# A fused layer kernel: three groups of matmul operands take other places in SBUF

**Trace summary.** One profiled execution on the slowest core, in us unless ns is written; L12 is line 12 of the kernel. 1 busy time (PEld: TensorE's weight loads), 2 busy tenths in 40 slices (PEclk: granted clock), 3 DMA queues, 4 the chain that ended last, 5 costly groups with the idle time before them and its releaser, 6 DMA issues.

```text
span 2032.9 us, 46801 instructions
## 1 busy us (share of the span) xinstructions
PE 1999.6 (98%) x17508; PEld 1972.9 (97%) x17508; DVE 1576.4 (78%) x4242; ACT 1260.2 (62%) x2495; POOL 68.4 (3%) x104
## 2 busy tenths in 40 slices
PE   7999999999999999999999999999999999999998
PEld 7999999999999999999999999999999999999998
DVE  7787778877778877787877788777788777878777
ACT  5665656665656666566656566665566665666564
POOL 0000000000000000000000000000000000000000
PEclk9999999999999999999999999999999999999999
DMA  8000000000000000000000000000000000000000
GB/s 295 7 12 12 12 7 6 12 12 11 12 1 11 12 12 12 11 1 12 11 12 12 7 6 12 12 11 12 1 11 12 12 12 12 1 12 11 12 7 7
DMA packets 23360, 34.22 MB, mean 17 GB/s; under 512 B 2945, under 2 KB 19713, under 8 KB 23186
## 3 DMA queue, kind: packets, MB, share of 16 engines
q1 hardware_dynamic: 23186, 31.46, 4.6%
HBM read 23.07 MB, written 8.39 MB: 15 GB/s over the span
## 4 chain that ended last, share of the span: by engine, by line
PE 61%; DVE 15%; ACT 12%; issue 11%; SPq 1%; DVEq 0%; DMA 0%; ACTq 0%; POOLq 0%; POOL 0%
PE fb L363 39%; PE ab L363 19%; ACT raw L784 4%; ACT L777 2%; DVE raw L934 2%; ACT hid0h L702 1%; DVE work L1039 1%; DVE work L1038 1%; DVE att L1010 1%; ACT hid1h L702 1%; DVE v L993 1%; DVE hid1l L837 1%; DVE small L985 1%; DVE small L983 1%; DVE small L1008 1%
## 5 line engine op out<-in xcount | busy, mean ns | idle before, releaser
L363 PE MATMUL fb<-hid1h,wwhole 128*128 128x256 f32 x2048 | 486.2, 282 | 17.0 <-DVE hid1l L837 16.2
L363 PE MATMUL fb<-hid1l,wwhole 128*128 128x256 f32 x2048 | 477.0, 278 | 0.0
L363 PE MATMUL fb<-hid0l,wwhole 128*128 128x256 f32 x2048 | 471.5, 278 | 0.0
L363 PE MATMUL fb<-hid0h,wwhole 128*128 128x256 f32 x2048 | 471.4, 278 | 0.0
L363 PEld LDWEIGHTS fb<-hid1h,wwhole 128*128 128x128 f32 x2048 | 385.4, 188 | 26.3 <-ACT hid1h L702 19.8
L363 PEld LDWEIGHTS fb<-hid1l,wwhole 128*128 128x128 f32 x2048 | 385.6, 188 | 0.0
L363 PEld LDWEIGHTS fb<-hid0l,wwhole 128*128 128x128 f32 x2048 | 385.3, 188 | 0.0
L363 PEld LDWEIGHTS fb<-hid0h,wwhole 128*128 128x128 f32 x2048 | 385.3, 188 | 0.0
L784 ACT ACTIVATE raw<-fb,sh_s 128x256 f32<-128x256 f32 x512 | 213.1, 467 | 197.8 <-PE fb L363 196.8
L363 PE MATMUL fb<-xnth,wwhole 128*128 128x256 f32 x1024 | 237.5, 276 | 0.0
L363 PE MATMUL fb<-xntl,wwhole 128*128 128x256 f32 x1024 | 237.3, 276 | 0.0
(11 more groups left out here) (210 smaller groups left out, 4638.1 us busy)
## 6 DMA issues: line engine op xcount, KB each, us to landing
xin<-x SPq DMA_DIRECT2D x32, 256.0 KB, 2.7
out<-xin SPq DMA_DIRECT2D x32, 256.0 KB, 2.2
stage_more<-stage_w SPq DMA_DIRECT2D x6, 512.0 KB, 7.2
sgate<-stage_w SPq DMA_DIRECT2D x4, 512.0 KB, 4.8
shift<-stage_w SPq DMA_DIRECT2D x4, 512.0 KB, 5.6
v<-stage_w SPq DMA_DIRECT2D x4, 512.0 KB, 5.8
raw<-stage_w SPq DMA_DIRECT2D x3, 512.0 KB, 6.0
mixed<-stage_w SPq DMA_DIRECT2D x3, 512.0 KB, 8.4
```

What stands on the lines that cost most here:

```text
L363: mm = pe.matmul(o, a, b, start=start and i == 0, stop=stop and i == len(pairs) - 1)
```

**Old kernel.**

- median of 3 runs: 2035.2 us (2034.15 to 2038.66)
- the profiled execution's own time: 2034.73 us
- its span in the trace: 2032.9 us
- PE matmul busy: 1999.6 us, 98%
- weight load (PEld) busy: 1972.9 us, 97%
- VectorE busy: 1576.4 us, 78%
- ScalarE busy: 1260.2 us, 62%
- share of the chain that ended last on PE: 61%
- granted TensorE clock, mean: 0.999

**Task.**

```python
xn = layernorm(x)
# attention, per sequence
u     = xn @ up_w.T                                   # 256 -> 512
shift = silu(causal_conv4(u))
q, k  = shift @ q_w.T, shift @ k_w.T                  # 512 -> 64
v     = sigmoid(u @ ig_w1.T @ ig_w2.T + ig_b2) * u
g     = softplus(shift @ g_w.T + g_b); tau = sigmoid(shift @ tau_w.T + tau_b)
kn    = k / norm(k) * g ** tau
o     = gla_chunk_scan(q * 64 ** -0.5, kn, v, -g * tau) + shift * residual_weight
xg    = o * silu(xn @ gate_w.T)
attn  = (xg * rsqrt(mean(xg * xg) + 1e-5) * norm_weight) @ down_w.T   # 512 -> 256
# feed-forward
h = silu(xn @ w1.T * s1) * (xn @ w2.T * s2)           # 256 -> 1024
h = gelu(h @ h1.T * sh1)                              # 1024 -> 1024
h = gelu(h @ h2.T * sh2)                              # 1024 -> 1024
ffn = h @ w3.T * s3                                   # 1024 -> 256
out = x + attn + ffn
```

**Change tried.**

`hid2h` and `hid2l` (the input of `w3`) are new names for `hid0`'s memory 64 bytes further on, and `xgh` and `xgl` (v, then the gated output) for `parth`'s and `partl`'s memory 64 bytes further on; 64 bytes are left free behind each pair. The weights of `w3` and `down` leave `wwhole`, `whi` and `wlo` for arrays at `lie_off(7)`. So in `w3` and `down` the loaded operand goes from 7 to 0 blocks and the moving one from 0 to 7. In the attention's output v goes from 7 to 0 and the scores stay at 7; `stateh` and `statel` go to 0, `kdq` (with the queries) stays at 7. Small arrays move before `hid1`, and `sgate`, `zs`, `v`, `small`, `work` and `att` begin 64 bytes later than before. No instruction is added or taken away, and no wait is changed.

```diff
--- before.py
+++ after.py
@@ -94,6 +94,14 @@
         def at_same_place(name, shape, dt, place):
             return nc.alloc_sbuf_tensor_at(name, shape, dt, offset=place)
 
+        def whole(name):
+
+            return w3whole[:, int(name[2:]), :] if name[:2] == "w3" else wwhole[:, WHOLE[name], :]
+
+        def split(name):
+
+            return (downh[:], downl[:]) if name == "down" else (whi[:, SPLIT[name], :], wlo[:, SPLIT[name], :])
+
         def next_place():
             return -(-nc.sbuf_base // 32) * 32
 
@@ -104,9 +112,9 @@
                 sb(f"gap{next_place()}", [P, gap // 4])
 
         wwhole_place = next_place()
-        wwhole = sb("wwhole", [P, len(WHOLE), STAGE], F32R)
-        whi = sb("whi", [P, len(SPLIT), STAGE], F32R)
-        wlo = sb("wlo", [P, len(SPLIT), STAGE], F32R)
+        wwhole = sb("wwhole", [P, len(WHOLE) - 2, STAGE], F32R)
+        whi = sb("whi", [P, len(SPLIT) - 1, STAGE], F32R)
+        wlo = sb("wlo", [P, len(SPLIT) - 1, STAGE], F32R)
         combh = sb("combh", [P, HB, R], F32R)
         combl = sb("combl", [P, HB, R], F32R)
         ig1w = sb("ig1w", [P, DB, R])
@@ -133,10 +141,25 @@
         general = sb("general", [1, 1], mybir.dt.int32)
 
 
+        lie_off(7)
+        w3whole = sb("w3whole", [P, 2, STAGE], F32R)
+        downh, downl = sb("downh", [P, STAGE], F32R), sb("downl", [P, STAGE], F32R)
         xin = sb("xin", [P, HALVES, NC, H])
         lie_off(7)
         xnth, xntl = sb("xnth", [P, HB, N], F32R), sb("xntl", [P, HB, N], F32R)
+        hid0_place = next_place()
         hid0h, hid0l = sb("hid0h", [P, FB, N], F32R), sb("hid0l", [P, FB, N], F32R)
+        behind_hid0 = sb("behind_hid0", [P, 16])
+        hid2h = at_same_place("hid2h", [P, FB, N], F32R, hid0_place + 64)
+        hid2l = at_same_place("hid2l", [P, FB, N], F32R, hid0_place + 4 * FB * N + 64)
+        stats = sb("stats", [P, NC, 6])
+        mv = sb("mv", [P, NC, 2])
+        varp, rstd = sb("varp", [P, NC]), sb("rstd", [P, NC])
+        ssk, rkn = sb("ssk", [P, NC]), sb("rkn", [P, NC])
+        msq, rms = sb("msq", [P, NC]), sb("rms", [P, NC])
+        nbt, later_k, earlier_q = sb("nbt", [P, 1]), sb("later_k", [P, 1]), sb("earlier_q", [P, 1])
+        qk_sum = sb("qk_sum", [P, NC])
+        lie_off(7)
         hid1_place = next_place()
         hid1h, hid1l = sb("hid1h", [P, FB, N], F32R), sb("hid1l", [P, FB, N], F32R)
         stage_more = at_same_place("stage_more", [P, 2, STAGE], F32, hid1_place)
@@ -150,7 +173,11 @@
         xbuf = sb("xbuf", [P, DB, W - 1 + N])
         shift = sb("shift", [P, DB, N])
         lie_off(7)
+        part_place = next_place()
         parth, partl = sb("parth", [P, DB, N], F32R), sb("partl", [P, DB, N], F32R)
+        behind_part = sb("behind_part", [P, 16])
+        xgh = at_same_place("xgh", [P, DB, N], F32R, part_place + 64)
+        xgl = at_same_place("xgl", [P, DB, N], F32R, part_place + 4 * DB * N + 64)
         sgate = sb("sgate", [P, DB, N])
 
         zs = sb("zs", [ZK, N], F32R)
@@ -167,18 +194,13 @@
         xn = work[:, DB * N:DB * N + NC * H].rearrange("p (c h) -> p c h", c=NC)
         sqsum = work[:, DB * N + NC * H:]
         att = sb("att", [P, NC, CH])
+        lie_off(7)
         atth, attl = sb("atth", [P, 3, CH], F32R), sb("attl", [P, 3, CH], F32R)
+        kdq = sb("kdq", [P, 2, N], F32R)
+        lie_off(0)
         stateh, statel = sb("stateh", [P, DI], F32R), sb("statel", [P, DI], F32R)
-        kdq = sb("kdq", [P, 2, N], F32R)
         kdh, kdl = (kdq[:, i, :].rearrange("p (c a k) -> p c a k", c=NC, a=2) for i in range(2))
         qhl = kdq[:, 0, :]
-        stats = sb("stats", [P, NC, 6])
-        mv = sb("mv", [P, NC, 2])
-        varp, rstd = sb("varp", [P, NC]), sb("rstd", [P, NC])
-        ssk, rkn = sb("ssk", [P, NC]), sb("rkn", [P, NC])
-        msq, rms = sb("msq", [P, NC]), sb("rms", [P, NC])
-        nbt, later_k, earlier_q = sb("nbt", [P, 1]), sb("later_k", [P, 1]), sb("earlier_q", [P, 1])
-        qk_sum = sb("qk_sum", [P, NC])
 
         fb = [ctx.enter_context(nc.psum_tensor(f"fb{i}", [P, 512], F32)) for i in range(4)]
         ab = [ctx.enter_context(nc.psum_tensor(f"ab{i}", [P, 512], F32)) for i in range(4)]
@@ -232,7 +254,7 @@
         q_s, k_s, bsum, t1, t2, t3, t4, t5 = (small[:, i, :] for i in range(8))
         e2, odd = att[:, 0, :], att[:, 1, :]
         qk = att[:, 0, :]
-        vh, vl = (t[:].rearrange("p d t -> p (d t)").rearrange("p (c d) -> p c d", c=NC) for t in (parth, partl))
+        vh, vl = (t[:].rearrange("p d t -> p (d t)").rearrange("p (c d) -> p c d", c=NC) for t in (xgh, xgl))
         CONSTS = [(ig1w, ig1t), (ig2raw, ig2t), (convw_s, convw), (convb_s, convb), (projb_s, projb), (resw_s, resw),
                   (normw_s, normw), (s1_s, s1), (s2_s, s2), (sh1_s, sh1), (sh2_s, sh2), (s3_s, s3), (ident_s, ident),
                   (masks_s, masks)]
@@ -368,15 +390,14 @@
                 return [(whi_b, ah), (whi_b, al), (wlo_b, ah)]
 
             def split_w(name, k, lo, hi, width):
-                i = SPLIT[name]
-                return whi[:, i, k * width + lo:k * width + hi], wlo[:, i, k * width + lo:k * width + hi]
+                return tuple(w[:, k * width + lo:k * width + hi] for w in split(name))
 
             def ffn_weight(exact, name, k, m):
 
 
                 if exact:
-                    return (wwhole[:, WHOLE[f"w3{k // 4}"], (k % 4) * H:(k % 4 + 1) * H] if name == "w3" else
-                            wwhole[:, WHOLE[f"{name}{k}"], m * P:(m + 1) * P])
+                    return (whole(f"w3{k // 4}")[:, (k % 4) * H:(k % 4 + 1) * H] if name == "w3" else
+                            whole(f"{name}{k}")[:, m * P:(m + 1) * P])
                 if name == "w3":
                     return stream[:, LOADS.index((name, k // 4)) % 2, (k % 4) * H:(k % 4 + 1) * H]
                 if name == "w2":
@@ -609,7 +630,7 @@
                     wb = ffn_weight(exact, "w3", k, None)
                     for c in range(NC):
                         t = slice(c * CH, (c + 1) * CH)
-                        mm = wide(fb[2 * c][:, 0:H], [(a, wb) for a in parts(exact, hid0h[:, k, t], hid0l[:, k, t])],
+                        mm = wide(fb[2 * c][:, 0:H], [(a, wb) for a in parts(exact, hid2h[:, k, t], hid2l[:, k, t])],
                                   start=(k == 0), stop=(k == FB - 1))
                 mm.then_inc(w3_mm.sem, 1)
 
@@ -622,7 +643,7 @@
                     pairs = []
                     for k in range(DB):
                         wh, wl = split_w("down", k, 0, H, H)
-                        pairs += [(parth[:, k, t], wh), (partl[:, k, t], wh), (parth[:, k, t], wl)]
+                        pairs += [(xgh[:, k, t], wh), (xgl[:, k, t], wh), (xgh[:, k, t], wl)]
                     mm = wide(ab[3][:, c * H:(c + 1) * H], pairs)
                 mm.then_inc(dn_mm.sem, 1)
                 pe.wait_ge(sqsum_d.sem, sqsum_d.at(me))
...
@@ -805,8 +826,8 @@
                     if b == 3:
 
                         act.wait_ge(xg_d.sem, xg_d.at(me))
-                        act.activation(parth[:], sgate[:], ACT.Copy).then_inc(xg_hi.sem, 1)
-                    gelu(h2_mm, sh2_s, hid0h, b, gelu2_d, hid2_hi, (lo[0].sem, lo[0].at(me, lo[1])))
+                        act.activation(xgh[:], sgate[:], ACT.Copy).then_inc(xg_hi.sem, 1)
+                    gelu(h2_mm, sh2_s, hid2h, b, gelu2_d, hid2_hi, (lo[0].sem, lo[0].at(me, lo[1])))
                     if b == 0:
                         act.wait_ge(att_d.sem, att_d.at(me))
                         act.activation(atth[:, 0:3:2, :], att[:], ACT.Copy).then_inc(att_hi.sem, 1)
...
@@ -1122,23 +1143,23 @@
                                                      ALU.mult, ALU.add)
                     o.then_inc(o_d.sem, 1)
 
-                hidden_low(hid0l, hid0h, 0, hid2_hi, hid2_lo)
+                hidden_low(hid2l, hid2h, 0, hid2_hi, hid2_lo)
                 if not (last and p == HALVES - 1):
                     variances(me)
                     normalise(me)
-                hidden_low(hid0l, hid0h, 1, hid2_hi, hid2_lo)
+                hidden_low(hid2l, hid2h, 1, hid2_hi, hid2_lo)
                 outputs(0)
                 outputs(1)
 
                 dve.wait_ge(o_d.sem, o_d.at(me))
                 dve.tensor_tensor(sgate[:], sgate[:], shift[:], ALU.mult).then_inc(xg_d.sem, 1)
-                hidden_low(hid0l, hid0h, 2, hid2_hi, hid2_lo)
+                hidden_low(hid2l, hid2h, 2, hid2_hi, hid2_lo)
                 if p == 0:
                     dve.wait_ge(st_hi.sem, st_hi.at(seq))
                     low(statel[:], ab[3][:], stateh[:]).then_inc(st_lo.sem, 1)
                 dve.wait_ge(xg_hi.sem, xg_hi.at(me))
-                low(partl[:], sgate[:], parth[:]).then_inc(xg_lo.sem, 1)
-                hidden_low(hid0l, hid0h, 3, hid2_hi, hid2_lo)
+                low(xgl[:], sgate[:], xgh[:]).then_inc(xg_lo.sem, 1)
+                hidden_low(hid2l, hid2h, 3, hid2_hi, hid2_lo)
                 if not (last and p == HALVES - 1):
```

(10 more changed lines are left out.)

**Outcome.** About level: a run takes 0.15% less time than it did.

The changed kernel takes 2032.1 us, the median of 20 runs (2030.01 to 2035.73), against 2035.22 us for the kernel before in 20 runs (2031.96 to 2038.66). The ratio is 0.9985, with a 95% interval of 0.9979 to 0.9992: 3.1 us faster. On a second chip, in a later comparison, the same two kernels took 2031.89 and 2037.66 us, ratio 0.9970 (0.9959 to 0.9981), 5.8 us. The changed kernel's two medians agree within 0.2 us; those of the kernel before differ by 2.4 us.

What follows compares the result with a forecast made beforehand. PE, busy for 98% of the span, was taken to set the time: number of matmuls times the distance between their starts. 2035.2 - 5.8 (w3 and down) - 1.7 (attention's output) = 2027.7 us, predicted as 2028 us, range 2020 to 2036 us.

Steps and rivals of the forecast that it cites:

- The main cause: In w3 and down, the slow pair (118 ns, 23 of 31 halves) would vanish: 0.25 us per half, 5.8 us.
- The term for the attention's output: Wide matmuls 120 ns apart, 512 in all, would go to 113.4 ns: 3.4 us, of which half counted, 1.7 us.
- the shifted small arrays: Their move, or the faster end, might send h1 and the projections into the slow rhythm, costing 12 us.
- The rival: h1 and projections slow in 18 more halves, 12 us, about 2040 us; slower by over 0.2% had chance 0.09.
- the case that had 0.17: Whole kernel: time within 0.2% of the kernel before, chance 0.17.
- the case that had 0.74: Whole kernel: faster than the kernel before by over 0.2%, chance 0.74.

Runs made afterwards that it cites:

- the four variants: w3 alone; v, gated output, down, state alone; weights at 6 blocks; all arrays moved with old relations, each against the changed kernel: 2032.43, 2035.9, 2034.57, 2038.62 us.

**Why the prediction was right in its mechanism and too large in its sum.**

**The main cause was foreseen.** The prediction said that the last layer w3 and down run in one of two rhythms, matmuls 118 or 113.4 ns apart, that the new places would make them fast, and that all of this lies on the path. The measured outcome, 2035.2 to 2032.1 us, has this cause: w3 and down were slow (118 ns) in 23 of 31 halves before and in 3 after, and took 211.4 us before and 206.9 us after in all 32 halves, 4.5 us of the 4.7 us between the two traced executions. On a second chip the counts were 25 and 4. With w3's new places alone, and v, down and the state as before, the kernel took 2032.4 us, 2.5 us less than the kernel before beside it. With the new places of v, down and the state and w3 as before it took 2035.9 us, no gain, though down was fast in 27 halves. It predicted 5.8 us for this term: the slow halves did not all vanish, and a fast w3 in the new places begins with two or three longer distances, so that it takes 3.65 us in the chain and not 3.63.

**The term for the attention's output was mis-sized.** The prediction gave 1.7 us for v's new place. The stage went from 101.7 to 100.9 us, 0.8 us. Its operands change place and width every few matmuls, and its first wide matmuls still start 120 ns apart. The prediction had counted half of 3.4 us without a row for the half, so this size was a guess.

**The sum put the cost of moving the other arrays at nothing, and there it failed.** The prediction counted 7.5 us of gain, and named the shifted small arrays only as a rival. The two terms came to 4.5 and 0.8 us in the traces, and the medians lie 3.1 us apart. With all arrays moved as in the change, but w3, down and the attention's output with their old relations, the kernel took 2038.6 us where the kernel before took 2034.9, 3.7 us more (ratio 1.0016, 1.0007 to 1.0026). From that starting point the new places bring 6.5 us. That this is near 7.5 is partly luck, since w3 and down were slow in 29 of 31 halves there and the prediction had counted from 23. Its trace is 4.3 us longer than that of the kernel before. 1.5 us of it lie in the slow w3 and down (6 halves more at 0.24 us), and 1.1 us in h2's last 84 matmuls (slow in 17 halves and not in 14, 84 x 4.4 ns each). Another 1.3 us lie in the first half, where the granted clock was at its lower level (0.50, 1.2 GHz) for about 3.4 us. The last is of that execution and need not belong to the kernel. Which moved array makes w3 slow more often was not separated; `work`, which the matmuls right in front of w3 read, is one that took another place.

**The rival had the wrong path.** The prediction feared that hidden layer h1 and the projections would go into the slow rhythm and cost 12 us. They went the other way, from 10 slow halves to none, h1 lost 5.7 us and the projections 0.9 us, and it was worth nothing: PE then waits 0.96 us and not 0.40 us before h2's 13th matmul for `hid1l`, which ScalarE and VectorE deliver at a fixed time after up. From the first matmul of up to that point 31 halves took 1129.4 us before and 1129.5 after. What PE did faster or slower by half a microsecond in front of that wait was free; what stands behind it, h2's remainder, the output, w3 and down, sets the time. h2's last 84 matmuls matter most there: a slow stretch costs 84 x 4.4 ns = 0.37 us, more than the 0.24 us of w3 and down, and it was slow in 14 and 15 halves (16 and 12 on the second chip). The change left it nearly alone, and neither the prediction nor the change aimed at it. The prediction saw that the chain begins behind down, and did not draw the second conclusion.

**What the two rhythms follow.** The prediction held that the arrangement, moving operand at 7 blocks and loaded one at 0, makes the fast rhythm likely, and that what stands before has a part. Both parts of this are needed. The arrangement is not enough: the last 16 matmuls of layer 1 have it, the prediction took that stage for its model of a fast one, and in the changed kernel they ran at 118 ns in 31 of 31 halves. In front of them one matmul reads the small array `zs`, which had gone from 7 to 0 blocks; with `zs` at 7 they ran at 113 ns in 31 of 31. The distance of the two operands is not the rule: with the weights at 6 blocks and the activations at 7, the same distance as in the changed kernel, the time was 2034.6 us, that of the kernel before, and w3 was slow in 28 of 31 halves of the one trace, which is of that kernel's slowest execution. The stage before is not the rule alone either. Where down lay differently from w3, it took over w3's rhythm in all 31 halves in one kernel (w3 new, down old) and turned it round in all 31 in another (w3 old, down new: 27 slow w3 with a fast down, 4 fast w3 with a slow down). Down changed in the same halves in which w3 did, without a wait between them, so the operands' places and the rhythm in front decide, not the work of the other engines. Why a change of places keeps the rhythm in one direction and turns it in the other was not settled.

**Range and chances.** 2032.1 us lies in the range of 2020 to 2036 us. The change made the kernel faster by 0.15% on the first chip, which is the case that had 0.17, and by 0.30% on the second, the case that had 0.74. The median of the kernel before differed between the chips by 2.4 us, that of the changed kernel by 0.2 us; a range for a gain of this size has to allow for that.

The Trainium skill, "TensorE: Matmul & The Clock Gate", section "Back-to-back issue gap", gives N / 2.4 + 2.5 ns for the distance of isolated matmuls and says that in a stream of weight loads and matmuls the distance is set by both. For 256 columns that is an estimate of 109 ns; the traces here show 113.4 and 118 ns at a granted clock of 0.999 (the 2.4 GHz level), both above it. The Trainium skill, "SBUF — State Buffer", section "SBUF: two separate sides", says that PE never waits on anyone at its port to SBUF. No run here speaks against that, but the runs show that PE's own pace depends on where its operands lie: 3.77 and 3.65 us for the same 32 matmuls.

**What to carry to other kernels.**

Before a stage is made faster, find the wait that ends its stretch: here a fixed chain through ScalarE and VectorE swallowed 5.7 us that TensorE saved in h1, in front of it, and the 4.5 us saved behind it counted. In a kernel bound by a dense row of matmuls, read the distance between starts, stage by stage and half by half, and not the mean duration; two values of the distance a few nanoseconds apart were worth 0.15 to 0.30% here. When arrays are moved for it, time a kernel with the same moves and the old relations too, since here the moves cost 3.7 us where the whole change gained 3.1. Move one array at a time, the operands of the short stages in between included, and do it on more than one chip.

**What the runs showed of the hardware.**

- The same matmuls (128 rows, 128 columns loaded, 256 moving, float32) ran 113.4 or 118 ns apart, without a wait, at the same granted clock (0.999). The rhythm was steady for up to 128 matmuls (h1 took 14.51 or 15.08 us) and settled within about three matmuls after a change of operands.
- The rhythm survived a change of stage where both operands kept their blocks: w3 and down agreed in 31 of 31 halves in every trace of a kernel in which both had the same arrangement. Where the loaded operand went from 7 to 0 blocks and the moving one from 0 to 7 between them, it turned round in 31 of 31 halves; with the opposite step it was kept in 31 of 31.
- One matmul in between seems to be enough. With its loaded operand `zs` at 7 blocks, layer 1 went on as before in 31 of 31 halves of two traces. With `zs` 64 bytes further on (modulo 512), its rhythm turned round in 31 of 31 halves of each of six traces. Other arrays had moved in these too, but no other operand near that stage.
- h1 was slow in 10 of 31 halves before and in none after, though none of its operands changed place modulo 512 bytes. With the arrays moved and the operands of the long stages related as before it was also slow in none. `zs` is the one operand in the stages right in front that changed its block in all these kernels; no kernel moved it alone.
- In the traces of four kernels the granted clock fell to 0.50 for about 3.4 us in the first half, and that half's part from up to h2's 13th matmul took 37.6 to 37.8 us and not 36.5.
- The chip of the four variants ran the kernel before in 2034.9 us and a second one in 2037.7 us. The changed kernel took 2032.1 us in the first comparison and 2031.9 us on that second chip.
